# A transformer layer for 16 small images: transfers, regroups and clearings shared anew, one output product moved

### Which function is being tuned?

```
x: (16, 3, 96, 96) f32; patches of 16 x 16 x 3 = 768 values, 36 tokens an image
y = rms_norm(patches, g1) @ Wp + bp             # 768 -> 192
h = rms_norm(y, g2)
# attention, 12 heads of 16, keys serve as values
qkv = _layernorm(h) @ w_qkv;  q, k = first two thirds
p = softmax(q k^T * 192 ** -0.5)
h = h + (p @ k) @ w_out
# feed-forward: 6 class tokens through pairs of 5 experts with a gate, 30 patch tokens through one MLP (768 wide)
n = _layernorm(h)
h[:, 6:] += gelu(n[:, 6:] @ moe0_W1 + moe0_b1) @ moe0_W2 + moe0_b2
h[:, i] += sum over 2 expert pairs (a, c): gate * (gelu(n[:, i] @ A1_W[a] + A1_b[a]) @ A2_W[c] + A2_b[c])
```

### What does the change do?

The loads of x's channel 1 move from ScalarE's queue to SyncE's, and both halves of Wp stand ahead of channel 2. VectorE regroups channel 1 and no longer channel 2, which GpSimd does; GpSimd clears the second half of k_bd ahead of its regroups, and ScalarE clears the first half. The orders of ScalarE, VectorE and TensorE in the embedding follow. GpSimd's pieces of w1_lo stand behind the scaling of units 4, 5 and 6, and three behind the last, instead of behind units 2 to 5 and two behind the last. The output product of tile 1 stands ahead of the values of the last unit, and 3 instead of 8 transposes of the identity stand ahead of the second norm's transposes. Left out below is only the declaration of the semaphore ka_ready.

```diff
@@ -74,7 +74,7 @@
 GROUPS1 = ((0, 2), (2, 3), (3, 5))
 NSUM = C * G + 1
 EARLY, MASKS, PMASKS = 11, 15, 12
-POOLED = (1, 3)
+POOLED = (2, 3)
 DVE_TAKES, ACT_TAKES = (2, 4, 6, 6, 6, 8), (2, 4, 6, 10, 14, 16)
 GROUPS2 = ((0, 1), (1, 3), (3, 5))
 
@@ -88,7 +88,7 @@
 F1_BANK, YU_BANK, YV_BANK, YP_BANK, CP_BANK, F2_BANK = (5, 4, 6, 7), 6, 7, 0, 1, (2, 3)
 
 WARM_BANK, WARM_UP, WARM_GAP = 2, 16, 4
-LATE_BANK, WARM_NORM = 2, 8
+LATE_BANK, WARM_NORM = 2, 3
 
 
 def vit_tower(nc: bass.Bass, x, g1, wp, bp, g2, w_qkv, w_out, moe_w1, moe_b1, moe_w2, moe_b2,
@@ -256,9 +256,10 @@
                     .then_inc(wp_in[q], 16)
 
             load_patches(sp, 0)
+            load_patches(sp, 1)
             load_weights(0)
+            load_weights(1)
             load_patches(sp, 2)
-            load_weights(1)
             load_patches(sp, 3)
             load_patches(sp, 4)
             load_patches(sp, 5)
@@ -364,7 +365,7 @@
                 nc.gpsimd.memset(k_bd[:, p], 0.0).then_inc(kz_ready, 1)
 
             pool.wait_ge(xr_ready, 1)
-            clear_keys(0)
+            clear_keys(1)
             regroup(POOLED[0])
             regroup(POOLED[1])
 
@@ -389,7 +390,6 @@
             pool.wait_ge(g2_in, 16)
             scaled(0)
             scaled(1)
-            clear_keys(1)
             pool.wait_ge(ss_ready, NP)
             nc.gpsimd.memset(p_sb[:].rearrange("r u (k g) j -> r (u k) g j", g=2)[:, :, 0, N:HPAD], 0.0).then_inc(pz_ready, 1)
             inverse_std(0, GROUPS1[0], 1)
@@ -435,12 +435,12 @@
                 embedding(t)
             for u in range(NU - 1):
                 scale_probs(u)
-                if NU - W1_STEPS <= u < NU - 2:
-                    low_w1(u - NU + W1_STEPS)
+                if u >= LATE:
+                    low_w1(u - LATE)
             scale_probs(NU - 1)
             inverse_std(1, GROUPS2[0], len(GROUPS1) + 1)
-            low_w1(W1_STEPS - 2)
-            low_w1(W1_STEPS - 1)
+            for i in range(NU - 1 - LATE, W1_STEPS):
+                low_w1(i)
             nc.gpsimd.memset(huT, 0.0).then_inc(consts, 1)
             for i, group in enumerate(GROUPS2[1:], 1):
                 inverse_std(1, group, len(GROUPS1) + i + 1)
@@ -469,7 +469,7 @@
                 if i in POOLED:
                     pe.wait_ge(xrp_ready, POOLED.index(i) + 1)
                 else:
-                    pe.wait_ge(xr_ready, (1, 0, 2, 0, 3, 4)[i])
+                    pe.wait_ge(xr_ready, (1, 2, 0, 0, 3, 4)[i])
                 for j in range(2):
                     if i == NP - 1:
                         pe.wait_ge(xta_ready, ACT_TAKES[i - 1] - 2 * (1 - j))
@@ -515,9 +515,9 @@
             embed(0, 0, 1)
             taken(1)
             embed(2, 0, 1)
-            transpose_patches(2)
             pe.wait_ge(wp_in[1], 16)
             embed(1, 0, 1)
+            transpose_patches(2)
             pe.wait_ge(pmasks, 7)
             pe.wait_ge(masks, EARLY)
             pe.wait_ge(ss_ready, C)
@@ -688,8 +688,9 @@
                     pe.wait_ge(sub_ready, NU)
                     pe.wait_ge(wo_in, 96)
                     output(0)
-
-            output(1)
+                if u == NU - 2:
+                    output(1)
+
             pe.wait_ge(ov_ready, NU // 2)
             pe.wait_ge(oa_ready, NU // 2)
             for t in range(CLS, NT):
@@ -848,7 +849,6 @@
 
 
             act.dma_start(g1_rows, g1.rearrange("(q f) -> q f", q=2)).then_inc(g1_in, 16)
-            load_patches(act, 1)
             act.wait_ge(consts, 1)
             nc.scalar.activation(y_sq[0:T, 0:PATCH], ident[0:T, 0:PATCH], ACT.Square).then_inc(ms2_ready, 1)
             def take_patches(i, j):
@@ -863,11 +863,16 @@
                     act.wait_ge(ss_ready, i - 2)
                 nc.scalar.activation(squares[i % 3], x_sb[:, i, :], ACT.Square).then_inc(sq_ready, 1)
 
+            nc.scalar.activation(k_bd[:, 0].rearrange("r b g j -> r (b g j)"),
+                                 ident[0:QR, 0:1].broadcast_to([QR, B * 2 * HPAD]), ACT.Copy,
+                                 scale=0.0).then_inc(ka_ready, 1)
             for i in range(C):
-                square_patches(i)
                 if i == 0:
+                    square_patches(0)
                     act.wait_ge(g1_ready, 1)
                 take_patches(i, 1)
+                if i + 1 < C:
+                    square_patches(i + 1)
             square_patches(3)
             take_patches(3, 0)
             take_patches(3, 1)
@@ -957,7 +962,8 @@
                                      .rearrange("r (n c) -> r n c", n=4), ACT.Copy).then_inc(pT_ready, 1)
 
             round_w1(0)
-            act.wait_ge(kz_ready, 2)
+            act.wait_ge(kz_ready, 1)
+            act.wait_ge(ka_ready, 1)
             take_k(0)
             double_ln1(3)
             double_ln1(4)
@@ -1146,16 +1152,16 @@
             nc.vector.tensor_copy(g1_sb[:].rearrange("p (q c) -> p q c", q=2),
                                   bank[G1_BANK][:, 0:KT].rearrange("p (c q) -> p q c", q=2)).then_inc(g1_ready, 1)
             dve.wait_ge(g1_ready, 1)
+            regroup(1)
             take_patches(0)
             sum_squares(0)
             take_patches(1)
-            regroup(2)
             sum_squares(1)
+            late_masks()
+            take_patches(2)
             sum_squares(2)
-            take_patches(2)
-            late_masks()
+            regroup(4)
             mean_squares(0)
-            regroup(4)
             sum_squares(3)
             dve.wait_ge(bp_in, 16)
             embedded(0)
@@ -1242,7 +1248,7 @@
             def take_k(ch):
                 dve.wait_ge(qk_ps, 4 * ch + 4)
                 if ch == 0:
-                    dve.wait_ge(kz_ready, 2)
+                    dve.wait_ge(kz_ready, 1)
                 nc.vector.tensor_copy(*key_block(k_bd, bank, ch, 1, 1)).then_inc(kd_ready, 1)
 
             take_q(0, 0)
```

More of the change, by code:

```diff
@@ L235, in vit_tower @@
             "h1_ready xn2_ready x2l_ready gate_step xn2c_ready hub_ready hvb_ready hc_ready eT_ready yu_ready part_ready cls_ready res_ready")
-        (sq_ready, xta_ready, pz_ready, xn2x_ready, ms2_ready, xnT_ready, w1_high, k_ready, qa_ready, e_ready, pT_ready, kp_ready, oa_ready,
+        (sq_ready, xta_ready, pz_ready, xn2x_ready, ms2_ready, xnT_ready, w1_high, k_ready, qa_ready, e_ready, pT_ready, kp_ready, oa_ready, ka_ready,
          x2T_ready, x2P_ready, x2h_ready, twice_ready, ge_ready, hu_ready, hv_ready, h_ready) = sems(
-            "sq_ready xta_ready pz_ready xn2x_ready ms2_ready xnT_ready w1_high k_ready qa_ready e_ready pT_ready kp_ready oa_ready "
+            "sq_ready xta_ready pz_ready xn2x_ready ms2_ready xnT_ready w1_high k_ready qa_ready e_ready pT_ready kp_ready oa_ready ka_ready "
             "x2T_ready x2P_ready x2h_ready twice_ready ge_ready hu_ready hv_ready h_ready")
```

### What does the profiler show before the change?

How to read it: one execution, slowest core, us unless ns; L and a number is a source line. 1 busy time by engine, 2 the same in 40 slices (tenths; PEclk the granted TensorE clock), 3 DMA queues, 4 the chain that set the end, 5 groups by cost and what they waited for, 6 DMA issues and landing times.

```text
span 88.1 us, 2099 instructions
## 1 busy us (share of the span) xinstructions
PE 79.1 (90%) x747; PEld 64.2 (73%) x747; DVE 55.4 (63%) x179; ACT 42.5 (48%) x115; POOL 35.1 (40%) x70
## 2 busy tenths in 40 slices
PE   3993999979999979999599998999999999999950
PEld 3972999959975867698499878941367767799940
DVE  2845978797679947989648724797888601142110
ACT  0645627990465747399957692142795522000000
POOL 6947034596751890333896667303180000000000
PEclk9999579999999999999999999999999999999998
DMA  0798989419411599999999999100000000001211
GB/s 1 225 255 220 232 188 189 75 47 289 63 37 4 122 362 334 250 227 239 255 244 342 332 319 298 34 0 0 7 4 0 0 0 0 7 0 49 68 45 39
DMA packets 13402, 11.90 MB, mean 135 GB/s; under 512 B 4846, under 2 KB 11440, under 8 KB 13392
## 3 DMA queue, kind: packets, MB, share of 16 engines
q1 hardware_dynamic: 13280, 11.47, 50.6%
q10 hardware_dynamic: 112, 0.30, 1.2%
HBM read 11.32 MB, written 0.44 MB: 134 GB/s over the span
## 4 chain that ended last, share of the span: by engine, by line
PE 67%; DVE 13%; POOL 6%; DMA 5%; issue 4%; ACT 1%; DVEq 0%; POOLq 0%
PE bank L491 11%; PE bank L837 9%; PE bank L610 6%; DMA x_buf<-in_x_dram 5%; PE bank L769 5%; DVE xr_buf L1193 3%; PE bank L655 3%; PE bank L773 3%; PE bank L571 3%; PE bank L639 3%; PE bank L626 3%; PE bank L818 2%; PE bank L480 2%; PE bank L824 2%; PE bank L574 2%
## 5 line engine op out<-in xcount | busy, mean ns | idle before, releaser
L491 PE MATMUL bank<-wp_g,xT_buf 128*128 128x192 f32 (+2 forms) x60 | 12.6, 357 | 0.0
L491 PEld LDWEIGHTS bank<-wp_g,xT_buf 128*128 128x128 f32 (+2 forms) x60 | 10.5, 197 | 0.0
L837 PE MATMUL bank<-w,x_buf 128*128 128x192 f32 (+1 forms) x48 | 8.1, 326 | 0.0
L429 POOL TENSOR_TENSOR p_sb<-s_sub,e_inv 108x288 f32<-108x288 f32 x8 | 5.3, 669 | 7.0 <-DVE e_inv L1228 7.0
L837 PEld LDWEIGHTS bank<-w,x_buf 128*128 128x128 f32 (+1 forms) x48 | 7.8, 183 | 0.0
L385 POOL TENSOR_TENSOR rs<-ve,neg_half 128x2 f32<-128x2 f32 (+1 forms) x6 | 3.9, 654 | 9.6 <-DVE ve L1134 5.8
L610 PE MATMUL bank<-k_bd,xr_buf 112*108 112x72 f32 x64 | 7.2, 258 | 0.5 <-DVE k_bd L1246 0.5
L610 PEld LDWEIGHTS bank<-k_bd,xr_buf 112*108 112x108 f32 x64 | 6.6, 174 | 1.4 <-DVE xr_buf L1193 0.7
L858 ACT ACTIVATE xT_buf<-bank,g_sb 128x144 f32<-128x144 f32 x16 | 5.0, 377 | 4.6 <-PE bank L480 4.6
L421 POOL TENSOR_TENSOR w_lo<-x_buf,w_hi 128x128 fp32r<-128x128 f32 x12 | 5.3, 466 | 1.5 <-ACT w_hi L881 1.5
L480 PE MATMUL bank<-to_q,xr_buf 96*128 96x96 f32 x36 | 4.5, 266 | 1.6 <-POOL xr_buf L360 1.5
(11 more groups left out here) (166 smaller groups left out, 182.6 us busy)
## 6 DMA issues: line engine op xcount, KB each, us to landing
a<-in_L_ffn_A_W_dram SPq DMA_DIRECT2D x5, 576.0 KB, 8.4
a<-in_L_ffn_A_W_dram SPq DMA_DIRECT2D x5, 384.0 KB, 4.9
x_buf<-in_x_dram SPq DMA_DIRECT2D x5, 288.0 KB
a<-in_L_ffn_A_W_dram SPq DMA_DIRECT2D x2, 480.0 KB, 9.2
wp_g<-in_L_tok_Wp_dram SPq DMA_DIRECT2D x2, 288.0 KB, 6.2
w<-in_L_ffn_moe_W_dram SPq DMA_DIRECT2D x1, 576.0 KB, 8.0
x_buf<-in_L_ffn_moe_W_dram SPq DMA_DIRECT2D x1, 384.0 KB, 3.4
x_buf<-in_L_ffn_moe_W_dram SPq DMA_DIRECT2D x2, 192.0 KB, 3.8
```

The lines of the kernel that those rows point to most:

```text
L429: nc.gpsimd.tensor_tensor(p_sb[:, u % RING, :, 0:N], e_sb[:, u % RING, :, :], e_inv[:, u % RING, :].rearrange("p (k o) -> p k o", o=1) .br ...
L491: last = nc.tensor.matmul(bank[EMB_BANK[t]][0:ROWS[t], 0:E], xT[:, kt, OFF[t]:OFF[t] + ROWS[t]], wp_g[:, (kt % 2) * C + kt // 2, :], start ...
L837: last = nc.tensor.matmul(bank[F2_BANK[i % 2]][0:ROWS[t], 0:E], hT[:, m, OFF2[t]:OFF2[t] + ROWS[t]], w2[:, m, :], start=(m == 0), stop=(m ...
```

### What were the times without the change?

| | before |
|---|---|
| median of 3 runs | 89.87 us (89.3 to 91.01) |
| profiled execution, its own time | 89.87 us |
| its span in the trace | 88.1 us |
| TensorE matmul busy | 79.1 us (90%) |
| VectorE busy | 55.4 us (63%) |
| ScalarE busy | 42.5 us (48%) |
| GpSimd busy | 35.1 us (40%) |
| granted clock of TensorE, mean | 0.977 |
| chain that ended last | TensorE 67%, VectorE 13%, GpSimd 6%, DMA 5% |

### Faster or slower?

The kernel now needs 1.3% more time.

| | before | after |
|---|---|---|
| median of 12 runs each | 90.51 us (89.2 to 93.16) | 91.13 us (90.51 to 93.28) |
| ratio | | 1.0126, 95% interval 1.0073 to 1.0178 |
| profiled execution, its own time | 89.87 us | 90.99 us |
| its span | 88.1 us | 89.2 us |
| TensorE matmul busy | 79.1 us | 79.2 us |

The kernel became slower by 1.3%. The ratio here, and those further down, compare undisturbed executions alone, of which the kernel before has only its two quickest in each group of experiments (88.22 and 88.96 us; 88.38 and 89.64 us), so that the ratios there lean upward against those of the medians.

What follows compares the result with a forecast made beforehand. The prediction took TensorE's waits at the start and in attention, the latter on the path that sets the end, as what counts. From 89.9 us, start 0, attention -0.9 and tile 1's product -0.1 gave 88.9 us, range 87.6 to 90.1.

Steps and rivals of the forecast that it cites:

- The start, counted 0: Embedding start: channel 1's transposes about 1.3 us earlier, channel 2 about 1.2 us later; gap moves behind channel 2, net 0.
- Attention, counted -0.9 us: Unit 3's probabilities: GpSimd's w1 subtractions move behind unit 4, removing 0.92 us of TensorE idling; minus 0.9 us at the end.
- Tile 1's product and the transposes, counted -0.1 us: Before the last values: product fills 0.33 us idle, class residual waits for values' copy, fewer transposes idle; minus 0.1 us.
- The way to the other side: At the start: TensorE idles over 1 us for channel 2's sums, clock falls to 0.50, start loses 2 us: 90.8 us.

### Why was the prediction wrong?

The forecast was 88.9 us, a gain of 1.0 us; the kernel became 1.3% slower, and 91.13 us lies above the range of 87.6 to 90.1 us. The forecast was reckoned from 89.87 us, the median of three executions of the kernel before, which over twelve was 90.51 us; 0.6 us of the miss in microseconds is that, and the rest is the change.

The main cause of the slowdown is VectorE's new order at the start: it sums the squares of channel 2 only after it has taken channel 2's transposes out of PSUM, and TensorE waits 1.44 us for the sum. With those two lines swapped in the changed kernel the wait was 0.20 us, the token sums behind it came 1.07 us earlier at like clock, and the slowdown no longer showed (89.60 us, against 90.79 us for the kernel before beside it, a ratio of 0.9897 with the interval from 0.9675 to 1.0119). With only the start changed, the median was 90.83 us against 89.66 us. Between the profiled executions before and after the change this is 0.63 us of a slowdown of 1.12 us, and tile 1's output product, 0.42 us, is nearly all the rest. The one saving that the change does bring, 0.92 us in attention, did not pay for them, as a stop of TensorE further on took it back; with the stop removed from the changed kernel it took 89.69 us, as long as the kernel before beside it (89.66 us).

Two steps of the prediction failed: that the start comes out even, and that the saving in attention reaches the end. A third, tile 1's product, had the wrong sign. The start is judged by the first token sums at full clock, first in the old order, then in the new:

```profile
11.77 0.59 PE L499 MATMUL bank<-ss,of_t 96*128 96x19 f32 x4
```

```profile
13.21 0.59 PE L500 MATMUL bank<-ss,of_t 96*128 96x19 f32 x4 [1.44 <-DVE ss L1061]
```

- **The start, counted 0.** The prediction reckoned that channel 1's transposes begin 1.3 us earlier, that channel 2 comes later, and that the two cancel. The gap moved behind channel 2, as it said, and the sum of its squares ended at 13.46 us, near the forecast 13.1 us. But channel 1's transposes began only 0.59 us earlier (7.73 against 8.32 us), as its load, now on SyncE's queue, landed by 6.72 us and VectorE then regroups it for 0.87 us. And the end of the sum was compared with a trace of before in which TensorE worked at half clock from 9 to 12 us; there the first token sums came at 13.04 us. At full clock in that stretch the old order gets there at 11.77 us (the kernel before with only the places of w1_lo changed), and the new order at 13.21 us (the changed kernel with the loads of the weights a2 and w2 held back). So the term was 0 where it is 0.6 us between the profiled executions before and after the change and 1.4 us at equal, full clock. In the changed kernel ScalarE had squared channel 2 by 10.83 us and VectorE stood idle for 1.01 us until 11.96 us: the sum, of 0.9 us, would have fitted in there.
- **Attention, counted -0.9 us.** The local size was right: the idle time of 0.92 us ahead of unit 3's transposes went. That this lies on the path that sets the end was the step that failed. In the values of unit 5 TensorE stops after 19 of 24 matmuls and goes on 1.3 to 1.6 us behind the end of a transfer of 16 KB on the instruction queue, which runs beside weight loads of 328 GB/s and does not come earlier when TensorE does. Before, the stop was 0.07 us; in the changed kernel it was 1.17 us, and with the new places of w1_lo alone 0.88 us, so that the stretch from the first scores to the first class products took 26.90 us instead of 27.08 us. With the same places and the loads of a2 and w2 held back there was no stop, and the stretch took 25.76 us.
- **Tile 1's product and the transposes, counted -0.1 us.** Together they are +0.42 us: from the end of unit 6's values to the class tile's residual it takes 2.82 us instead of 2.40 us with these two edits alone. The idle 0.33 us was filled, but the product takes 0.83 us, which puts off the last values by 0.5 us, and behind them nothing is left to run while ScalarE copies them (0.43 us) and TensorE is released (0.14 us). The prediction named that wait and priced it too low. The fewer transposes do stand in idle time: TensorE waits 0.65 us behind the three.
- **The way to the other side** named in the prediction, a clock that falls while TensorE waits for channel 2's sums, had the right wait and the wrong price: TensorE did wait 1.44 us, its clock stayed at full after that, and the loss is the wait itself.

### What carries over to other kernels?

When an engine's list is reordered, look for the operation that another engine waits for, and put it ahead of those that could wait, as soon as its input is there; idle time of the engine just ahead of it, here 1.01 us, says that it could have come earlier. A microsecond saved on TensorE in the middle of heavy weight traffic may be waited off again further on: a long stop in the middle of a uniform group, with no engine named, at the same matmul in every trace, was its sign here, and holding back a load that wasn't needed yet took it away. Compare the starts of two kernels only where TensorE's clock was the same in both traces.

### What did the runs show of the hardware?

**Instructions late.** In five of six kernels that load the weights a2 and w2 during attention, TensorE stopped in the values of unit 5 for 0.07 to 1.54 us, always after 19 of 24 matmuls, and in the sixth for 0.01 us. It went on 1.29 to 1.59 us behind the end of the third 16 KB transfer of a queue of kind "instruction". With these loads held back until unit 5 was done, in two kernels, that transfer came 3.7 us earlier and the stop was gone. That it carries TensorE's instructions is inferred from this pattern; the trace doesn't name the engine, and what fills the 1.3 to 1.6 us isn't shown.

**A clock that the column doesn't show.** Timeline of the changed kernel, TensorE, the same six transposes three times:

```profile
5.56 1.22 PE L480 MATMUL bank<-to_q,xr_buf 96*128 96x96 f32 x6
...
7.73 1.22 PE L480 MATMUL bank<-to_q,xr_buf 96*128 96x96 f32 x6
...
11.51 0.66 PE L480 MATMUL bank<-to_q,xr_buf 96*128 96x96 f32 x6
```

The granted clock is printed as 1.00 throughout, but the transposes took 1.22 us up to 9 us and 0.66 us later: the trace's first record of the clock is at 10.3 us, and what lies ahead of it is printed as full. By their durations TensorE ran at 1.2 GHz there and at 2.4 GHz after. In the trace of before the first record is at 5.5 us, and the same transposes took 0.69 us at 5.72 us; then the clock fell to half from 8.9 to 12.3 us, behind an idle time of 1.48 us. In the kernel with only the w1_lo places changed, whose start is the same as that of before, the first record is at 6.3 us, TensorE idled 1.20 us ahead of channel 1's transposes, and the clock didn't fall. So one and the same start of the list met two courses of the clock, and its second token sums came at 19.37 or at 18.17 us, a difference as large as the one that the change made.

The Trainium skill's page "TensorE: Matmul & The Clock Gate", Part 1, states that the point at which the clock rises varies from run to run of one kernel. The traces agree: in the four with the start as changed the first record of full clock is at 5.7, 6.4, 10.3 and 10.7 us, with TensorE's work up to 5.5 us the same.
